# GNN kernel, last stage: one of five converted slots given up, three raw pair buffers made five

**Profile.** How to read it: one execution, slowest core, us unless ns; L and a number is a source line. 1 busy time by engine, 2 the same in 40 slices (tenths; PEclk the granted TensorE clock), 3 DMA queues, 4 the chain that set the end, 5 groups by cost and what they waited for, 6 DMA issues and landing times. The chain is left out here.

```text
span 13843.3 us, 151624 instructions
## 1 busy us (share of the span) xinstructions
PE 7164.9 (52%) x44130; PEld 5810.4 (42%) x44130; DVE 7167.8 (52%) x18509; ACT 4855.9 (35%) x7954; POOL 5410.8 (39%) x5426
## 2 busy tenths in 40 slices
PE   2333333325555555550053000036399999999788
PEld 2222222214454444440032000035255788888676
DVE  5556555634444444442042000158378777777666
ACT  0000000003333333330042000014288777777566
POOL 4555555555555555555714777720300000000111
PEclk6555555556666666665576555568699999999899
DMA  3334333423222222227185000039366888888798
GB/s 125 121 121 133 127 121 120 137 80 66 64 65 63 64 65 63 65 57 40 29 219 147 20 20 20 3 84 223 76 204 204 240 272 254 274 253 271 158 186 173
DMA packets 2774800, 1739.57 MB, mean 126 GB/s; under 512 B 1804710, under 2 KB 2613388, under 8 KB 2773940
## 3 DMA queue, kind: packets, MB, share of 16 engines
q1 hardware_dynamic: 2434740, 1298.35, 36.7%
q10 hardware_dynamic: 165920, 277.72, 5.6%
q0 software_dynamic: 173408, 154.46, 5.0%
HBM read 1065.70 MB, written 506.69 MB: 114 GB/s over the span
## 5 line engine op out<-in xcount | busy, mean ns | idle before, releaser
L838 POOL DMA_INDIRECT records<-RT,IDX x1664 | 1620.3, 974 | 1470.2 <-ACT RT L1598 972.1
L808 POOL DMA_INDIRECT G<-node_table,IDX x1664 | 1605.3, 965 | 1351.7 <-issue 1286.0
L882 POOL DMA_INDIRECT adj<-OH,EA x1664 | 1720.2, 1034 | 639.3 <-issue 639.3
L1276 PE MATMUL PS<-ring_f,terms_r 128*128 128x448 f32 x8232 | 1725.0, 369 | 34.3 <-DVE ring_f L2525 24.9
L1276 PEld LDWEIGHTS PS<-ring_f,terms_r 128*128 128x128 f32 x8232 | 1531.7, 188 | 216.7 <-DVE ring_f L2525 68.5
L2525 DVE CAST ring_f<-raw_f 128x1792 fp32r<-128x1792 uint8 x1323 | 1409.3, 1092 | 395.3 <-DMA raw_f<-adj 245.2
L1762 ACT CAST ring_f<-raw_f 128x1792 fp32r<-128x1792 uint8 x882 | 1465.5, 1691 | 418.4 <-DMA raw_f<-adj 260.3
L1052 PE MATMUL PS<-OH 128*98 128x128 bf16 x3328 | 453.5, 317 | 1806.9 <-remote 855.4
L1052 PEld LDWEIGHTS PS<-OH 128*98 128x98 bf16 x3328 | 365.8, 199 | 1973.4 <-remote 884.3
L2037 DVE TENSOR_TENSOR_SCAN S<-M,S,PS 128x512 f32<-128x512 bf16 x621 | 791.8, 1275 | 748.8 <-issue 517.1
L2030 DVE TENSOR_SCALAR OH<-iota_b,AG 128x128 bf16<-128x128 bf16 (+1 forms) x4480 | 836.0, 269 | 567.5 <-issue 290.6
(11 more groups left out here) (404 smaller groups left out, 14295.4 us busy)
## 6 DMA issues: line engine op xcount, KB each, us to landing
raw_f<-adj SPq DMA_DIRECT2D x2205, 224.0 KB
adj<-Z ACTq DMA_DIRECT2D x105, 1568.0 KB
AG<-adj SPq DMA_DIRECT2D x735, 224.0 KB
G<-records SPq DMA_DIRECT2D x624, 128.0 KB
M<-same_dst SPq DMA_DIRECT2D x416, 128.0 KB
fill_rows<-Z ACTq DMA_DIRECT2D x104, 512.0 KB
runs_l<-R SPq DMA_DIRECT2D x208, 256.0 KB
G<-fill_rows SPq DMA_DIRECT2D x208, 256.0 KB
```

The costliest lines, as they stand in the source:

```text
L808: pool.indirect_dma_start(G[:, i, q * D:(q + 1) * D], None, table, bass.IndirectOffsetOnAxis(ap=IDX[:, i, q:q + 1], axis=0)).then_inc(sem( ...
L838: pool.indirect_dma_start(rec, bass.IndirectOffsetOnAxis(ap=IDX[:, i, q:q + 1], axis=0), RT[:, i, q, :], None).then_inc(sem(f"scattered{i} ...
L882: pool.indirect_dma_start(adj_cells, bass.IndirectOffsetOnAxis(ap=CELL[:, at:at + 1], axis=0), VAL[:, at:at + 1], None).then_inc(sem(f"cel ...
L1276: m = pe.matmul(half_of(x, h)[:, c, :], stat, RINGF[q % NR][:, h * QW + c * HW:h * QW + (c + 1) * HW], start=K == 0, stop=False, skip_grou ...
```

**Old kernel.**

| | us |
| --- | --- |
| time before (median of 3; 13832.89 to 13850.3) | 13834.2 |
| profiled execution: own time, and its span | 13845.09, span 13843.3 |
| first and last conversion of a pair's tile by ScalarE begin at | 12936.1 and 13808.9 |
| conversion of one tile: ScalarE, VectorE (median) | 1.692, 1.094 |
| 40 matmuls (ten tiles) of TensorE at full clock, from 13214.24 | 8.41 |
| issue of one transposing DMA on SyncE's queue (minimum, median, maximum) | 1.232, 1.703, 3.462 |
| waits for a pair's DMA, 12950 to 13820: VectorE, ScalarE | 229.2, 155.8 |
| waits for TensorE (a slot), same stretch: ScalarE, VectorE | 104.7, 49.6 |

**Computes.**

```python
h = jnp.maximum(_layernorm(x, axis=-1), 0.0)
x = x + _L2_gnn_ref(h, node_vec1, edge_index, edge_weight, ...)   # third layer
h = jnp.maximum(_layernorm(x, axis=-1), 0.0)
x = x + _L3_gnn_ref(h, edge_index, edge_attr_32, ...)             # fourth layer
return x

def _L2_gnn_ref(mu, x, edge_index, edge_w, W1, W2, W3, W4):
    h_x = relu(x @ W1.T); h_e = relu(edge_w[:, None] @ W2.T); h_mu = relu(mu @ W3.T)
    cat_feat = jnp.concatenate([h_x[dst], h_e, h_mu[dst]], axis=1)
    agg = jax.ops.segment_sum(cat_feat, src, num_segments=n_nodes)
    return relu(h_x + h_mu + relu(agg @ W4.T))

def _L3_gnn_ref(x, edge_index, edge_attr, u, batch, W1, b1, W2, b2):
    # per source node: sum, max and mean of the edges' 32 attributes, then a small MLP
    h = jnp.concatenate([seg_sum, seg_max, seg_mean, u[batch]], axis=1)
    return jax.nn.relu(h @ W1 + b1) @ W2 + b2
```

**Patch.** The ring has four converted slots in this stage (`NE`), and the place of the fifth holds two more raw pair buffers, so that there are five (`NRAW`). The DMA of a pair now waits for the pair five before, and the conversion of a tile for the use of the tile four before. ScalarE's copy of the sums out of PSUM comes behind the group's fourth tile instead of its fifth. Five pairs instead of three are read ahead of the stage. Sizes, number and form of all transfers, conversions and matmuls stay.

```diff
--- before.py
+++ after.py
@@ -404,7 +404,10 @@
         MV = [over(f"v_part{i}", [P, QW], F32, MID_AT[3 + i]) for i in range(2)]
         SQ = over("squares", [P, QW], F32, MID_AT[5])
         L_TAIL, RT_TAIL = G_END + SLOT, R_TAIL + SLOT
-        RAWP = [over(f"pair_raw{i}", [P, 2 * QW], U16, at) for i, at in enumerate([EA_AT + 3 * SLOT, L_TAIL, RT_TAIL])]
+        RAWP = [over(f"pair_raw{i}", [P, 2 * QW], U16, at) for i, at in enumerate([EA_AT + 3 * SLOT, L_TAIL, RT_TAIL, R_TAIL, R_TAIL + HALF])]
+        NRAW = len(RAWP)
+        NE = NR - 1
+        assert NRAW <= NR
         ENDS = [over("ends_b0", [P, GT * EW], F32, L_TAIL + HALF), over("ends_b1", [P, GT * EW], F32, HC_AT)]
         TS = over("attr_t", [P, GT * (2 * NS + AD)], F32, RT_TAIL + HALF)
         t1, t2, t3 = TS[:, 0:GT * NS], TS[:, GT * NS:2 * GT * NS], TS[:, 2 * GT * NS:GT * (2 * NS + AD)]
@@ -752,13 +755,13 @@
             def pairs_raw(b):
                 g, m = PAIR[b]
                 rows = adj_pairs[(g - 1) * 2 * QW:g * 2 * QW, m * P:(m + 1) * P]
-                sp.dma_start_transpose(RAWP[b % 3][:, 0:rows.shape[0]].unsqueeze(1), rows).then_inc(sem(f"ring_in{b % 3}"), 16)
+                sp.dma_start_transpose(RAWP[b % NRAW][:, 0:rows.shape[0]].unsqueeze(1), rows).then_inc(sem(f"ring_in{b % NRAW}"), 16)
 
             sp.wait_ge(sem("group_used"), LAYERS * NG2 + 2)
             for s in range(2):
                 v_in(s)
             sp.dma_start(CRE[:, :], dbc(runs_e[H - 1:H, 0:EW], P)).then_inc(sem("carry_e"), 16)
-            for b in range(3):
+            for b in range(NRAW):
                 pairs_raw(b)
             for s in range(NG2):
                 sp.wait_ge(sem("tt_ready"), LAYERS * NG2 + s + 1)
@@ -772,8 +775,8 @@
                 sp.dma_start(out[:, g * GW2:(g + 1) * GW2], X[:, g * GW2:(g + 1) * GW2]).then_inc(sem("out"), 16)
 
             for b, (g, m) in enumerate(PAIR):
-                if b >= 3:
-                    for n in pair_tiles(b - 3):
+                if b >= NRAW:
+                    for n in pair_tiles(b - NRAW):
                         if ON_ACT[n]:
                             sp.wait_ge(sem("conv_a"), A_AT[n])
                         else:
@@ -1461,7 +1464,7 @@
                     stat = TERMSR[:, K * 2 * D:(K + 1) * 2 * D] if K < NJ else VTR[:, (K - NJ) * 2 * D:(K - NJ + 1) * 2 * D]
                     for h in range(2):
                         for c in range(2):
-                            m = pe.matmul(half_of(0, h)[:, c, :], stat, RINGF[n % NR][:, h * QW + c * HW:h * QW + (c + 1) * HW],
+                            m = pe.matmul(half_of(0, h)[:, c, :], stat, RINGF[n % NE][:, h * QW + c * HW:h * QW + (c + 1) * HW],
                                           start=K == 0, stop=K == NJ + NV - 1, skip_group_check=True)
                     m.then_inc(sem("ring_free"), 1)
             turned(NG2 - 1)
@@ -1880,14 +1883,14 @@
             for n, (g, K) in enumerate(TILE):
                 if ON_ACT[n]:
                     b = pair_of(n)
-                    act.wait_ge(sem(f"ring_in{b % 3}"), 16 * (LOADED + b // 3 + 1))
-                    act.wait_ge(sem("ring_free"), RE + n + 1)
-                    raw = RAWP[b % 3].bitcast(U8).rearrange("p (s e) -> p s e", e=2)
-                    act.copy(RINGF[n % NR][:, :], raw[:, 0:2 * QW, K % 2]).then_inc(sem("conv_a"), 1)
+                    act.wait_ge(sem(f"ring_in{b % NRAW}"), 16 * (LOADED + b // NRAW + 1))
+                    act.wait_ge(sem("ring_free"), RE + NR + n + 1 - NE)
+                    raw = RAWP[b % NRAW].bitcast(U8).rearrange("p (s e) -> p s e", e=2)
+                    act.copy(RINGF[n % NE][:, :], raw[:, 0:2 * QW, K % 2]).then_inc(sem("conv_a"), 1)
                 r = K // NR
+                if K == NE - 1 and g >= 2:
+                    evacuate(g - 2)
                 if K % NR == NR - 1:
-                    if r == 0 and g >= 2:
-                        evacuate(g - 2)
                     if g == 1 and r == 6:
                         for i in range(3):
                             act.wait_ge(sem(f"layer_table{i}"), (LAYERS + 1) * (16 * PER_SLOT[i]))
@@ -2726,13 +2729,13 @@
                 if not ON_ACT[n]:
                     if K < NJ:
                         b = pair_of(n)
-                        dve.wait_ge(sem(f"ring_in{b % 3}"), 16 * (LOADED + b // 3 + 1))
-                        dve.wait_ge(sem("ring_free"), RE + n + 1)
-                        raw = RAWP[b % 3].bitcast(U8).rearrange("p (s e) -> p s e", e=2)
-                        dve.tensor_copy(RINGF[n % NR][:, :], raw[:, 0:2 * QW, K % 2]).then_inc(sem("conv_d"), 1)
+                        dve.wait_ge(sem(f"ring_in{b % NRAW}"), 16 * (LOADED + b // NRAW + 1))
+                        dve.wait_ge(sem("ring_free"), RE + NR + n + 1 - NE)
+                        raw = RAWP[b % NRAW].bitcast(U8).rearrange("p (s e) -> p s e", e=2)
+                        dve.tensor_copy(RINGF[n % NE][:, :], raw[:, 0:2 * QW, K % 2]).then_inc(sem("conv_d"), 1)
                     else:
-                        dve.wait_ge(sem("ring_free"), RE + n + 1)
-                        dve.tensor_tensor(RINGF[n % NR][:, :].rearrange("p (j c) -> p j c", c=P), rowbc(iota_f[:, :], 2 * GT),
+                        dve.wait_ge(sem("ring_free"), RE + NR + n + 1 - NE)
+                        dve.tensor_tensor(RINGF[n % NE][:, :].rearrange("p (j c) -> p j c", c=P), rowbc(iota_f[:, :], 2 * GT),
                                           bc(srj[:, (K - NJ) * 2 * GT:(K - NJ + 1) * 2 * GT], [P, 2 * GT, P]), ALU.is_equal).then_inc(sem("conv_d"), 1)
                 r = K // NR
                 if K % NR == NR - 1:
```

**Forecast.** The prediction took the last stage to be bound by its transposing DMAs. It summed 22 us from group ends and the start and 32 us within groups to 54 us off 13834, giving 13780 us, between 13735 and 13820.

**Effect.** Change in run time: -0.35%.

| | us |
| --- | --- |
| before, median (runs taken beside those of the change) | 13836.8 |
| changed, median | 13788.8 |
| ratio, 95% interval | 0.9965 [0.9954, 0.9976] |
| profiled spans: before, changed | 13843.3, 13786.5 |

The change takes 48 us off the time. The profiled spans differ by 56.8 us. So the stage is measured on its own from here on, from that first conversion to ScalarE's last copy of a group's sums. The groups are measured from one copy of the sums to the next.

The account below looks back on a forecast made before the run.

Parts of the forecast that it names:

- Bounded by the DMA queue: Last stage: its transposing DMAs set the pace, their queue busy 94.6% of it, at about 208 GB/s away from group ends.
- The gap at the group ends: Last stage, group ends: queue stands still about 11 us; longer lead fills 3.2 us of each, 22 us over seven.
- The stretches within the groups: Last stage, inside groups: mean rate rises from 208 to about 217 GB/s, transfers from 757 to 725 us, saving 32 us.
- The first part of the stage: Ahead of the first group: the longer lead saves as much as at a group's end, 3.2 us.
- detours of VectorE and TensorE: Last stage: three buffers loop in about 6 us, 2.1 us a pair, the queue's own rate, so each detour idles it.
- One slot fewer costs little: Last stage's ring: losing one converted slot costs little, since converters wait more for DMA than for TensorE.
- The way to the slower side: Last stage: four slots lock engines in step; 1 us more at some 50 detours gives 13885 us; chance of slower 0.07.

**Why the prediction was right, and where its reason for part of the gain was too simple.**

The main cause of the 48 us is that the last stage goes at the pace of its transposing DMAs, and that the two additional raw buffers keep their queue from standing still. Of an average group of the stage, 126.1 us before and 119.0 changed, the queue had no packet for 18.0 us before and 11.7 changed: 6.3 of the 7.1 us. With the slot given up alone, and no buffer had for it, the kernel took 1.0005 of before (0.9992 to 1.0019). With one buffer for it, it took 0.9984, with two 0.9965. From the first conversion to the last copy of the sums the stage took 893.3 us before and 844.5 changed: 48.8 us, the whole of the measured gain.

**Bounded by the DMA queue: right.** The number and size of the transfers stayed the same, as did every conversion and matmul. Moving a group's 49 pairs took 107.3 us of the changed kernel's group and 108.1 of the one before, and between 106.4 and 108.3 in all kernels with three or more DMAs allowed; with the changed kernel held to two DMAs at once it took 111.3, and the stage grew by 39.5 us. The prediction read a share of 94.6% as a queue that is busy for 94.6% of the time. That reading was wrong, without harm to the sum: the share adds up packets' times, the changed kernel has 103.7% by the same count, and before the change the queue was without a packet for 18.0 of 126.1 us, 14%. The Trainium skill, "Perfetto Trace Analysis", section "Optimization Strategy", says that a gap which keeps coming back on the engine that ought to be saturated can mean that there is too little on-chip memory for the next tile. This trace agrees: at each group end the queue moved nothing for 11.0 to 12.2 us while VectorE made the virtual tiles, and for 6.7 to 8.0 with two raw buffers more.

**The gap at the group ends, 3.2 us of each: right, and a little too small.** The prediction counted the lead of the DMA over TensorE, 10 tiles before and 13 after, 1.5 pairs. The traces show 0.78 MB more in the 26 us about an end, 1.7 pairs, 3.7 us. Each raw buffer brought one pair there (0.48 MB for the fourth, 0.50 MB for the fifth), and the lost slot cost 0.4 pair. For the six ends this makes 22 us, where 19 were forecast.

**The stretches within the groups, 32 us or 4.6 us of each of seven: the over-sized term.** The prediction had the mean rate go from 208 to 217 GB/s. It went to 214.2. With the 10 us just ahead of each end, where 221.0 became 234.7, a group gained 3.2 us there and the six groups 19 us, where 27 were forecast. While the queue moved packets its rate between the ends was already 216.4 GB/s before, and 217.1 changed; the prediction in effect let all of the 3.5 us of standstill in a stretch go, and 1.1 stayed. The fourth buffer already brought all that there was to have (213.8 GB/s), and the fifth none.

The first part of the stage, up to the first copy of the sums, holds one lead and one group's transfers; 3.2 + 4.6 = 7.8 us were forecast, and it became 6.0 us shorter. So the 54 us forecast stand against 22 + 19 + 6 = 47 by the rates and 48.8 by the stage's own time. That forecast and measurement lie within 6 us of each other is in part luck: the scatter between two traces of kernels that behave alike is as large, and the ends came out above their term while the rest came out below.

**The reason for it, detours of VectorE and TensorE: right for most of it.** The prediction held that three buffers go round in about 6 us, just at the queue's own rate, so that each detour leaves the queue idle. With the stage's side work cut to stubs, the kernel with three buffers stood still for 1.1 us of a stretch instead of 3.5, and its rate rose from 208.0 to 213.8 GB/s. Two more buffers, with the side work in place, did the same. But five buffers were still at 217.6 with the same stubs, 3.8 GB/s more than three; of these, 0.8 us a group is standstill that three buffers have even without detours. How the rest divides is not shown.

What the prediction left out is the number of DMAs under way. Held to two at once, with all five buffers in place, the rate fell to 201.7 GB/s, under that of the kernel before, and the stage rose to 884.0 us; held to three, it stayed at 213.6 and 850.4, and nothing was ever seen to wait for the bound. Between the ends the kernel before had 2.1 under way on average and three for 16% of the time, the changed kernel 2.3 and three for 31%, and never four. From the release of a buffer to the landing of its next pair, the single DMA pieces of the chain of waits are 3.9 to 6.0 us long before (median 4.6, 13200 to 13300; the 3.9 to 4.6 us that the prediction went by are their shorter half), and 4.3 to 6.8 us in the changed kernel (median 5.6, 13175 to 13275; lines of its chain of waits: start, us, what):

```profile
13218.24 5.65 DMA pair_raw<-adj
13223.92 1.70 ACT ring_f L1889
...
13231.62 5.67 DMA pair_raw<-adj
13237.31 1.18 ACT ring_f L1889
13238.48 5.04 DMA pair_raw<-adj
```

Each DMA takes longer and a pair still lands every 2.14 us (0.459 MB at 214 GB/s), since more overlap. It is the issue that got longer, from 1.8 to 2.0 us in the mean; from its end to the landing it was 3.0 us in both. How much of the gain between the ends belongs to the detours and how much to the overlap can't be divided exactly: a detour holds a buffer, and a held buffer is a DMA not under way.

The Trainium skill, "DMA: Bandwidth & Descriptors", section "Latency and other measured facts", has 261 GB/s as measured for a transposing DMA with a non-contiguous middle dimension. The rates here stayed below that figure: between the group ends the best mean of any run was 217.6 GB/s. No run here shows whether this transfer is of that kind.

**One slot fewer costs little: right.** Four slots and three buffers took a group of 126.2 us against 126.1. After the change the converters waited longer for a slot (VectorE 96.6 us instead of 49.6, ScalarE 145.1 instead of 104.7) and less for the DMA (132.2 instead of 229.2, 62.8 instead of 155.8).

**The way to the slower side, 13885 us by some 50 detours of 1 us more: it did not happen.** If four slots had put ScalarE, VectorE and TensorE into step, four slots with three buffers should have shown it, without any gain to hide it; that kernel was within 0.2% of before.

**What to carry to other kernels.**

Where a stream is bound by DMA and the converters are faster than it, try spending memory on raw buffers rather than on converted ones: here a raw pair of 3,584 bytes a partition holds two tiles and a converted slot of 7,168 only one, so that the same memory buys four tiles of read-ahead for one. Count the lead in tiles or bytes over the longest stop of the consumer; here each buffer filled its own size of that stop. For the steady rate between the stops, count in the trace how long the queue has no packet at all: what it moves while it moves is about the rate that a longer lead can reach (216.4 GB/s before, 214.2 reached). Then ask how many transfers are really under way, with the buffer under conversion taken off, and try one more buffer before two.

**What the runs showed of the hardware.**

- The rate of the transposing DMAs grows with how many are under way, up to three: 201.7 GB/s with at most two, 213.6 with at most three, 214.2 with five buffers free for them. Without the time in which the queue had no packet these are 208.2, 215.9 and 217.1.
- The DMA share is no measure of how full the queue is. It is packets' time added up, and was 1.02 at 203 GB/s (at most two), 1.08 at 208 (before) and 1.17 at 216 (changed) in the stretches shown above. A share about 1.0 looked like a queue at its limit, and was not.
- SyncE's issue of one transposing DMA had a median of 1.703 us before, 1.974 us changed and 1.417 us with at most two under way: it was longer where more were under way. A pair landed 3.0 us after the end of its issue in each of these kernels.
- Between the group ends of the changed kernel SyncE was issuing for 92% of the time (78% before), 2.0 us for each pair against a pair every 2.14 us, and never had four under way. So there the issue may be the limit and not the DMA engines. Whether it holds the rate down, or is only stretched by a full queue, was not tested.
